# A transformer block on one core: one order of slots for all engines, or a table of turns for each engine

### What is the reference?

```python
x = _layernorm(x + L0_attn(x))            # "mixer": gated state-space scan, 4 heads of 64, state 128
x = _layernorm(x + L0_xattn(x, ctx_768))  # "cross": attention on 154 context rows, 16 heads of 8
x = _layernorm(x + L0_ffn(x))             # "choice": 2 of 8 experts per item, gelu
x = _layernorm(x + L1_attn(x))            # self-attention with a time bias, 16 heads
x = _layernorm(x + L1_xattn(x, ctx_768))  # "text": top-32 cross-attention, FiLM, FFT convolution (s4d), feed-forward
x = _layernorm(x + L1_ffn(x))             # "mixture": 2 hops, 6 experts + 2 shared, top-2 per token, rms norm
```

### What does the change do?

The hand-written slot lists (`MIXER`, `CROSS`, `CHOICE`, `SPECTRUM`, `TEXT`, `MIXTURE`) and `merged` go. A yield carries no slot any more; it only ends a piece, and many yields are added, most in front of waits, so pieces are smaller. `TURNS` holds for each kind of woven block and each engine a list of (strand, number of pieces). Strand 0 is the mixer, the spectrum or the text; strand 1 is cross and choice, the bias stage, or the mixture. What the list leaves over follows, strand 0 first. Every engine has its own list. The instructions themselves, their waits and their tiles stay as they were.

```diff
-DONE = 1 << 30
-
-
-def weave(order, *programs):
-
-    at = [next(program) for program in programs]
-    for who, slot in order:
-        while at[who] <= slot:
-            at[who] = next(programs[who], DONE)
-
-
-def merged(*slots):
-
-    marks = []
-    for who, lengths in enumerate(slots):
-        whole, upto_here = sum(lengths), 0
-        for slot, length in enumerate(lengths):
-            upto_here += length
-            marks.append((upto_here / whole, who, slot))
-    return [(who, slot) for _, who, slot in sorted(marks)]
-
-
-def run_block(nc, order, *stages):
+def weave(turns, programs):
+
+    for who, count in turns:
+        for _ in range(count):
+            next(programs[who], None)
+    for program in programs:
+        for _ in program:
+            pass
+
+
+def run_block(nc, turns, *stages):
 
     with nc.Block(no_gpsimd_drain=True) as block:
         @block.tensor
         def _(eng):
-            weave(order, *[stage["tensor"](eng) for stage in stages])
+            weave(turns.get("tensor", ()), [stage["tensor"](eng) for stage in stages])
 
         @block.scalar
         def _(eng):
-            weave(order, *[stage["scalar"](eng) for stage in stages])
+            weave(turns.get("scalar", ()), [stage["scalar"](eng) for stage in stages])
 
         @block.vector
         def _(eng):
-            weave(order, *[stage["vector"](eng) for stage in stages])
+            weave(turns.get("vector", ()), [stage["vector"](eng) for stage in stages])
 
         @block.gpsimd
         def _(eng):
-            weave(order, *[stage["gpsimd"](eng) for stage in stages])
+            weave(turns.get("gpsimd", ()), [stage["gpsimd"](eng) for stage in stages])
 
         @block.sync
         def _(eng):
-            weave(order, *[stage["sync"](eng) for stage in stages])
+            weave(turns.get("sync", ()), [stage["sync"](eng) for stage in stages])
...
-MIXER = ([("small", 4.0), ("gates", 5.0), ("dt", 5.0), ("cum", 5.0), ("theta", 4.0), ("bh", 4.0), ("rot", 6.0),
-          ("turn", 5.0), ("dif", 4.0), ("le", 3.0)]
-         + [(f"{part}{c}", us) for c in range(T) for part, us in (("B ", 2.5), ("K ", 3.5), ("G ", 2.5))]
-         + [("gated", 4.0), ("in", 3.0), ("stats", 2.5), ("apply", 2.5), ("emit", 2.0)])
-MIXER_AT = {name: i for i, (name, _) in enumerate(MIXER)}
-
-
...
         for n in range(NSTEP + 6):
-            yield CROSS_AT[f"step{n}"]
+            yield
             if n % 2 == 1 and 3 <= n < NSTEP + 2:
                 evacuate((n - 3) // 2)
             if n + 1 < NSTEP:
+                yield
                 minimum(n + 1)
...
+TURNS = {
+    "mixer": {
+        "tensor": ((1,1), (0,4), (1,4), (0,1), (1,2), (0,2), (1,2), (0,1), (1,7), (0,2), (1,5), (0,1), (1,11),
+            (0,2), (1,3), (0,1), (1,2), (0,1), (1,6), (0,1), (1,10), (0,2), (1,5), (0,1), (1,5), (0,1), (1,2),
+            (0,1), (1,2), (0,1), (1,2), (0,1), (1,5), (0,2), (1,2), (0,1), (1,5), (0,1), (1,3), (0,1), (1,2), (0,1),
+            (1,3), (0,1), (1,1), (0,2), (1,1), (0,2), (1,1), (0,2), (1,1), (0,2), (1,1), (0,1), (1,20)),
+        "scalar": ((1,5), (0,1), (1,2), (0,4), (1,2), (0,2), (1,2), (0,2), (1,2), (0,1), (1,2), (0,1), (1,8), (0,2),
+            (1,4), (0,1), (1,2), (0,1), (1,2), (0,1), (1,4), (0,1), (1,4), (0,1), (1,2), (0,1), (1,2), (0,2), (1,2),
+            (0,2), (1,2), (0,2), (1,12), (0,2), (1,6), (0,2), (1,8), (0,2), (1,5), (0,2), (1,1), (0,1), (1,10)),
+        "vector": ((1,5), (0,3), (1,8), (0,6), (1,6), (0,2), (1,2), (0,2), (1,2), (0,1), (1,1), (0,1), (1,1), (0,2),
+            (1,2), (0,1), (1,2), (0,2), (1,4), (0,1), (1,4), (0,1), (1,2), (0,1), (1,2), (0,1), (1,2), (0,1), (1,2),
+            (0,1), (1,4), (0,1), (1,4), (0,1), (1,4), (0,3), (1,2), (0,1), (1,2), (0,4), (1,4), (0,2), (1,2), (0,1),
+            (1,3), (0,1), (1,1), (0,3), (1,6), (0,3), (1,2), (0,3), (1,2), (0,1), (1,11), (0,1), (1,1), (0,1),
+            (1,1), (0,1), (1,4), (0,1), (1,4)),
+        "gpsimd": ((1,14), (0,1), (1,10), (0,1), (1,6), (0,1), (1,6), (0,1), (1,2), (0,2), (1,4), (0,2), (1,2),
+            (0,1), (1,2), (0,1), (1,2), (0,1), (1,2), (0,1), (1,2), (0,1), (1,2), (0,2), (1,2), (0,1), (1,10)),
+    },
+    "spectrum": {
+        "tensor": ((0,1), (1,37), (0,1), (1,53), (0,1), (1,2), (0,1), (1,1), (0,1), (1,19), (0,1), (1,2)),
+        "scalar": ((1,7), (0,5), (1,6), (0,1), (1,58), (0,2), (1,2), (0,7), (1,16)),
+        "vector": ((0,2), (1,3), (0,2), (1,1), (0,1), (1,1), (0,1), (1,4), (0,1), (1,4), (0,1), (1,4), (0,1), (1,2),
+            (0,2), (1,4), (0,1), (1,4), (0,1), (1,2), (0,1), (1,4), (0,1), (1,4), (0,2), (1,40), (0,1), (1,1),
+            (0,1), (1,1), (0,3), (1,1), (0,1), (1,1), (0,1), (1,3), (0,2), (1,14), (0,1), (1,2), (0,1), (1,2)),
+        "gpsimd": ((1,4), (0,1), (1,62)),
+        "sync": ((0,1), (1,3)),
+    },
+    "text": {
+        "tensor": ((0,2), (1,2), (0,5), (1,1), (0,1), (1,1), (0,3), (1,20), (0,1), (1,6), (0,1), (1,2), (0,1),
+            (1,2), (0,2), (1,1), (0,3), (1,2), (0,1), (1,2), (0,1), (1,2), (0,1), (1,4), (0,1), (1,2), (0,1), (1,5),
+            (0,1), (1,1), (0,1), (1,3), (0,1), (1,1), (0,1), (1,2), (0,1), (1,5), (0,1), (1,1), (0,1), (1,4), (0,1),
+            (1,1), (0,1), (1,1), (0,1), (1,1), (0,1), (1,1), (0,9)),
+        "scalar": ((0,2), (1,1), (0,5), (1,1), (0,1), (1,1), (0,2), (1,1), (0,1), (1,1), (0,3), (1,13), (0,1),
+            (1,1), (0,4), (1,1), (0,1), (1,1), (0,1), (1,1), (0,1), (1,5), (0,1), (1,3), (0,1), (1,1), (0,1), (1,1),
+            (0,1), (1,3), (0,1), (1,1), (0,1), (1,1), (0,1), (1,2), (0,1), (1,4), (0,1), (1,1), (0,1), (1,1), (0,2),
+            (1,1), (0,9)),
+        "vector": ((1,2), (0,5), (1,2), (0,5), (1,1), (0,4), (1,2), (0,1), (1,7), (0,1), (1,3), (0,1), (1,1), (0,7),
+            (1,2), (0,1), (1,1), (0,3), (1,2), (0,2), (1,1), (0,1), (1,1), (0,2), (1,1), (0,5), (1,1), (0,2), (1,1),
+            (0,3), (1,3), (0,1), (1,17), (0,2), (1,1), (0,1), (1,1), (0,4), (1,4), (0,3), (1,1), (0,1), (1,2),
+            (0,1), (1,3), (0,1), (1,1), (0,1), (1,1), (0,1), (1,1), (0,8)),
+        "gpsimd": ((0,1), (1,1), (0,15)),
+        "sync": ((1,1), (0,1)),
+    },
+    "start": {
+        "scalar": ((1,1), (0,34)),
+        "vector": ((0,2), (1,1), (0,1), (1,3), (0,51)),
+        "sync": ((1,1), (0,1)),
+    },
+}
...
-                run_block(nc, merged(mixer_us, cross_us), mixer_of(tiles, None, cross["read"]), cross)
+                run_block(nc, TURNS.get("mixer", {}), mixer_of(tiles, None, cross["read"]), cross)
...
-            run_block(nc, merged([us for _, us in SPECTRUM], cross_us), spectrum, cross)
+            run_block(nc, TURNS.get("spectrum", {}), spectrum, cross)
...
-        run_block(nc, merged(text_us), text_of(0, None))
+        run_block(nc, {}, text_of(0, None))
...
-            run_block(nc, merged(text_us, mixture_us + [6.0]), text_of(b, experts["read"]), experts)
+            run_block(nc, TURNS.get("text", {}), text_of(b, experts["read"]), experts)
```

More of the change, by code:

```diff
@@ L611, in tensor @@
         for h in range(2):
-            yield MIXER_AT["gated"]
+            yield
             cols = slice(h * LN_HALF, (h + 1) * LN_HALF)
+            yield
             eng.wait_ge(s["tg"], 2 * h + 2)
@@ L862 @@
 B_SEMS = (STACK_SEMS + "proj vp bo pad sc mn p rest tm tr pt ptr pv re rex rt rtb ot out " + norm_names("cx"))
-CROSS = ([("proj", 3.0), ("split", 5.0), ("first", 8.0)] + [(f"step{n}", 1.5) for n in range(NSTEP + 6)]
-         + [("ot", 2.0), ("in", 2.5), ("stats", 2.5), ("apply", 2.5), ("emit", 2.0)])
-CROSS_AT = {name: i for i, (name, _) in enumerate(CROSS)}
 def cross_tiles(nc, stack, tag):
@@ L1062, in vector @@
         eng.tensor_tensor(bo[:, :], ps[:, 2, P:P + 1], K["x0_bo"], ALU.add).then_inc(s["bo"], 1)
-        yield CROSS_AT["first"]
+        yield
         minimum(0)
         for n in range(NSTEP + 6):
-            yield CROSS_AT[f"step{n}"]
+            yield
             if n % 2 == 1 and 3 <= n < NSTEP + 2:
@@ L1107 @@
 C_SEMS = "mean logits pick pad nm ee share xb chosen w1 w2 hid g down acc"
-CHOICE = ([("mean", 3.0), ("choose", 3.0), ("weigh", 8.0)] + [(f"unit{n}", 2.2) for n in range(2 * FT + 2)]
-          + [("in", 2.5), ("stats", 2.5), ("apply", 2.5), ("emit", 2.0)])
-CHOICE_AT = {name: i for i, (name, _) in enumerate(CHOICE)}
 def choice_tiles(nc, stack, tag, cross):
@@ L1279, in program @@
             yield from one(eng)
-            for slot in two(eng):
-                yield slot + count
+            yield
+            yield from two(eng)
         return program
@@ L1464 @@
 K_SEMS = "chain args small targs iargs trig tab etab prod ks ksc kf"
-def table_slots(n):
-    return [(f"tables {n} {c}", 3.0) for c in range(3)]
-SPECTRUM = ([("dt a", 4.0), ("dt b", 4.0), ("args", 6.0)] + table_slots(0) + [("poles", 5.0), ("zeros", 5.0)]
-            + table_slots(1) + [("up 0", 3.0), ("prod 0", 3.0), ("tail 0", 1.5)]
-            + table_slots(2) + [("up 1", 3.0), ("prod 1", 3.0), ("tail 1", 1.5)]
```

(42 more changed lines are left out.)

475 lines of the change are left out of this document (278 added, 197 removed).

### Where does the old version spend its time?

How to read it: one execution, slowest core, us unless ns; L and a number is a source line. 1 busy time by engine, 2 the same in 40 slices (tenths; PEclk the granted TensorE clock), 3 DMA queues, 4 the chain that set the end, 5 groups by cost and what they waited for, 6 DMA issues and landing times. The chain is left out here.

```text
span 1800.6 us, 22911 instructions
## 1 busy us (share of the span) xinstructions
PE 1239.7 (69%) x7112; PEld 745.3 (41%) x7112; DVE 1091.6 (61%) x3528; ACT 866.2 (48%) x2157; POOL 186.4 (10%) x334
## 2 busy tenths in 40 slices
PE   4655859466868566594455596467786877778787
PEld 3533536344445344362233363343443343335332
DVE  5547459467467375495775394925765675576544
ACT  4246339474367463393753294224443632454333
POOL 2213100023000032001210000200110020002000
PEclk8667669777779578797566797678797889789888
DMA  2010010100020100112000122000000000000000
GB/s 92 7 46 1 24 52 33 28 26 1 30 78 7 47 1 24 45 40 73 27 1 25 47 86 80 1 1 14 1 1 7 14 0 0 20 0 0 6 1 6
DMA packets 35117, 44.59 MB, mean 25 GB/s; under 512 B 13874, under 2 KB 25508, under 8 KB 34614
## 3 DMA queue, kind: packets, MB, share of 16 engines
q1 hardware_dynamic: 34998, 43.18, 7.1%
HBM read 34.83 MB, written 8.34 MB: 24 GB/s over the span
## 5 line engine op out<-in xcount | busy, mean ns | idle before, releaser
L1397 ACT ACTIVATE a_p<-a_p,a_mn 128x512 f32<-128x512 f32 x192 | 136.8, 715 | 45.9 <-DVE a_mn L1426 45.7
L1426 DVE CUSTOM_DVE_ANT_0 a_p<-ps,nbias 128x512 f32<-128x512 f32 x192 | 125.8, 685 | 45.4 <-PE ps L1350 44.9
L1358 PE MATMUL ps<-k_small,a_p 128*128 128x128 f32 x768 | 121.7, 284 | 3.7 <-DVE a_pt L1326 2.5
L1358 PEld LDWEIGHTS ps<-k_small,a_p 128*128 128x128 f32 x768 | 94.2, 146 | 41.6 <-issue 16.6
L1350 PE MATMUL ps<-a_ks,a_qs 72*128 72x512 bf16 x192 | 76.9, 413 | 47.8 <-DMA a_qs<-q_parts 47.8
L2326 DVE TENSOR_TENSOR e_h<-e_h,e_g 128x512 f32<-128x512 f32 x64 | 44.0, 688 | 108.3 <-ACT e_g L2255 107.8
L1008 ACT ACTIVATE c_p<-ps,c_mn 128x154 f32<-128x154 f32 x192 | 72.7, 387 | 76.9 <-DVE c_mn L1039 75.0
L1039 DVE TENSOR_REDUCE c_mn<-ps 128x2 f32<-128x308 f32 x96 | 45.1, 475 | 89.7 <-PE ps L904 89.7
L2247 ACT ACTIVATE e_h<-ps,k_cols 128x512 f32<-128x512 f32 x64 | 44.0, 687 | 95.9 <-PE ps L2166 87.2
L904 PE MATMUL ps<-c_ks,c_qs 72*128 72x154 bf16 x192 | 35.5, 280 | 66.5 <-DMA c_qs<-cross_q_parts 31.8
L923 PE MATMUL ps<-k_small,c_p 128*128 128x128 f32 x192 | 50.0, 354 | 37.1 <-DVE c_pt L1047 32.1
(11 more groups left out here) (594 smaller groups left out, 3308.3 us busy)
## 6 DMA issues: line engine op xcount, KB each, us to landing
c_qs<-cross_q_parts SPq DMA_DIRECT2D x12, 288.0 KB
a_ks<-k_parts SPq DMA_DIRECT2D x36, 96.0 KB
a_qs<-q_parts SPq DMA_DIRECT2D x12, 288.0 KB
k_fwd<-in_fwd SPq DMA_DIRECT2D x1, 2048.0 KB, 7.5
k_inv<-in_inv SPq DMA_DIRECT2D x1, 2048.0 KB, 8.1
c_pt<-in_experts SPq DMA_DIRECT2D x6, 258.0 KB, 3.1
c_pt<-in_experts SPq DMA_DIRECT2D x6, 256.0 KB, 3.5
xin<-in_x SPq DMA_DIRECT2D x5, 256.0 KB, 5.7
```

Of the source, the lines that this page charges most:

```text
L1358: mm = eng.transpose(ps[:, 4 + n % 3, k * P:(k + 1) * P], p[:, n % 8, k * P:(k + 1) * P], K["ident"])
L1397: eng.activation(p[:, n % 8, :], p[:, n % 8, :], ACT.Exp, bias=mn[:, n:n + 1], scale=-1.0, accum_out=rs[:, t, h:h + 1]).then_inc(s["p"], 1)
L1426: eng.tensor_tensor_reduce(p[:, n % 8, :], ps[:, g, :], K["nbias"][:, at:at + S], 1.0, 3.0e38, ALU.add, ALU.min, mn[:, n:n + 1]).then_inc( ...
```

### What were the times without the change?

| | us |
|---|---|
| time, median of 3 runs (lowest, highest) | 1797.26 (1797.06, 1803.16) |
| the profiled execution, its own time | 1802.51 |
| its span, first to last instruction | 1800.6 |
| PE busy, share of the span | 1239.7 (69%) |
| DVE busy | 1091.6 (61%) |
| ACT busy | 866.2 (48%) |
| POOL busy | 186.4 (10%) |
| mean granted TensorE clock, of full speed | 0.785 |

### What happened to the run time?

New time over old: 0.9565, so faster.

| | before | after |
|---|---|---|
| median time, 4 runs each | 1800.21 us | 1722.15 us |
| range of the runs | 1797.06 to 1807.03 | 1719.92 to 1727.16 |
| ratio, 95% interval | | 0.9565 [0.9527, 0.9603] |
| span of the profiled execution | 1800.6 us | 1721.0 us |
| granted TensorE clock, mean of the span | 0.785 | 0.804 |

A forecast was written before the change was run, and what follows sets the result against it. In-order queues standing at one strand's wait were taken to bound the woven blocks. Text 24, mixer 18 and spectrum 10 make 52 us, lowered to 47 and taken from 1797: 1750 us, range 1705 to 1793.

The forecast's parts named there:

- In-order queues standing at one strand's wait bound these blocks: Seven woven blocks: no engine is full; a queue stands at one strand's wait while the other strand has work.
- The change adds or removes no arithmetic, transfer or buffer: Whole change: it only moves pieces within each queue and cuts them finer, so the work stays the same.
- what it can win is idle time: Seven woven blocks: the whole gain, 47 us, was to come from engines standing idle.
- 10 us of idle time: Spectrum's block, where VectorE idles 68 us: an estimated gain of 10 us.
- 6 us per mixer block, a fifth of VectorE's wait for scores: Three mixer blocks: 6 us each, a fifth of VectorE's 29.3 us wait for scores, 18 us in all.
- 8 us per text block, a fifth of TensorE's idle time: Three text blocks: about 8 us each, a fifth of TensorE's 37 us outside its work, 24 us in all.
- The way to the slower side: Text blocks: nine last TensorE pieces run alone, some 10 us more each; without other gains 1827 us; chance of slower 0.10.
- I take off a little less, since separate tables can put two engines out of step: Whole kernel: the summed gain of 52 us was cut to 47 us because each engine has its own list.

### Why the forecast of a gain was right and its size too small

**The main cause.** The kernel got faster mainly because its strands are cut into finer pieces, so that each in-order queue can put a short step of one strand between steps of the other. The fine pieces were also run in one order common to all engines, made by one rule: by and large, each piece is marked with the moment at which it would start if its strand ran alone. So ordered, without lists that favour any engine, the kernel took 1747.7 us against 1802.2 before (ratio 0.9708 [0.9672, 0.9744]), which is 54.6 of the 78 us. The same rule over the coarse pieces of before gave 1823.7 us (1.0131 [1.0097, 1.0165]). So the cut is worth 76 us by this rule, and 55 us against the hand-written order of before; the fine pieces in that order were not run. None of the five other arrangements tried over the coarse pieces beat the kernel before; they took 1803 to 1824 us.

The other 25 us (1747.7 to 1722.2) come with the tables, in which each engine has a list to itself. Whether some other order common to all engines would bring them too was not tried. In the profiles, which lie 18.5 us apart, the tables win 19.9 us in the spectrum's block (185.4 us against 165.5) and 9.8 from the last attention block to the end, and lose 8.9 in the three mixer blocks and 2.3 in the attention blocks. In the spectrum's block ScalarE's list holds the spectrum's sines back until the cross attention's exponentials are done and so loads tables 7 times instead of 24. The loads are not the whole of it: with the places of the fine pieces shifted at random, the block took 182.7 us with 8 loads.

**"In-order queues standing at one strand's wait bound these blocks": right.** Ahead of one minimum VectorE had run a combine and two differences in one go while finished scores waited, and TensorE stood 3.15 us and ScalarE 3.01. With the pieces cut, the minimum goes in between, at 0.47 us, and ScalarE stands 1.67. The Trainium skill, "Trainium Architecture — The Big Picture", section "Inside one NeuronCore", has each engine run its own instruction stream and meet the others only at semaphores. The runs agree: the same matmuls and the same VectorE instructions took from 1722 to 1883 us, by their order in the queues alone.

**"The change adds or removes no arithmetic, transfer or buffer", and "what it can win is idle time": the first holds, the second failed.** Matmuls (7112), VectorE instructions (3528) and transfers are the same. But TensorE's busy time fell by 32.9 of the 79.6 us between the two profiles, and ScalarE's by 21.1. TensorE's idle time alone fell by 46.7 us, and 47 had been forecast for the whole: what was missed is the busy time. That the idle time agrees so well is in part luck, as it does so for the mixer and text blocks but is 3.5 us of TensorE in the spectrum's block, for which 10 us of idle time had been counted.

ScalarE's part is that the order on it decides how often it changes its function table: in the spectrum's block 21 loads before and 7 after (107 and 93 in the whole program), at 1.283 us each. That is 18.0 us of ScalarE's time in the block, whose busy time fell from 81.83 to 62.53 us. With the coarse pieces of before and a list of its own for each engine, the block took 170.5 us with 7 loads; with coarse pieces in one order it took 179.4 with 19. The prediction had counted 10 us for this block, as a share of VectorE's idle time. It was 14.5 us, and the table loads, which the profile of before showed, were not looked at. No run changed ScalarE's list alone, so how much of the 14.5 us they are stays open.

**"6 us per mixer block, a fifth of VectorE's wait for scores": the term that was mis-sized.** It was 15.2, 13.1 and 14.1 us in the three blocks. Of these 6.5, 5.7 and 6.3 us are idle time of TensorE, about what had been forecast. The other 8.7, 7.4 and 7.8 us are its busy time, which the sum had put at nothing without a reason: the same 489 matmuls of the second block took 100.75 us before and 93.36 after, with a granted clock of 0.73 and 0.80.

The busy time goes with the clock. In the trace of before two shapes show both levels, which are the two of 1.2 and 2.4 GHz. The four small products of the scan took 0.70 us at one place of the block and 0.45 at another,

```profile
463.35 0.70 PE L607 MATMUL ps<-mix_lw,mix_raw 128*64 128x128 f32 x4
...
475.90 0.45 PE L607 MATMUL ps<-mix_lw,mix_raw 128*64 128x128 f32 x4
```

and a pair of expert products took 2.03 us at 465.31 and 1.02 at 468.05; the granted clock was 0.55 from 459.7 to 468.0 and 1.00 from 468.0 to 477.9. The Trainium skill, "TensorE: Matmul & The Clock Gate", Part 1, says that a gate gives the array the one rate or the other by how busy it has been. The trace agrees: in both kernels the first pair of expert products, behind a wait of 2.69 and 3.75 us for the weights, took 2.08 us, and the same product took 1.02 a pair after TensorE had worked without a pause. The mean clock of a block doesn't price its matmuls, since it counts idle time too: with the coarse pieces in the one order made by the rule it was 0.80 as well, and TensorE was busy for 99.63 us. What differs is how much of the busy time lies at the lower level: 51.3 us before, 42.8 in that run and 34.2 after. As an estimate from these figures, 17.1 us of work done in half the time would be 8.5 us less; 7.4 were measured.

A large part of the busy time comes from where the mixer's scan ends. In the kernel before, steps of the scan stood between the expert products at the end of the block, and this part fell from 35.2 to 26.1 us. With the scan put back there, the kernel took 1734.8 us: two of the blocks grew by 5.6 and 3.8 us, and TensorE's busy time in them by 4.9 and 4.7, its idle time by 0.8 and -0.9. With the coarse pieces and only the scan ended early, a block gained 6.2 to 7.4 us; in two of them TensorE's busy time fell by 4.9 and 8.0 us, while its idle time stayed (58.0 and 57.2 us before, 56.7 and 57.7 so). The finer cut acts mostly on idle time: by the same rule for the order, fine pieces had 6.4 and 7.8 us less of it than coarse ones in these blocks, and 2.8 and 3.7 us less busy time.

**"8 us per text block, a fifth of TensorE's idle time": right in size, for a reason that stays open.** The period of a text block fell by 7.2 us, from 160.8 to 153.6, and the stretch from the last attention block to the end, which holds all three, by 24.6 us. TensorE's idle time in it fell from 36.5 to 30.0 us, about a fifth. But the two waits that the step named didn't give it: VectorE's for the gated tile and ScalarE's for the hidden product came to 47.0 us together before and 55.0 after. What is shown is that the finer cut gives it (154.2 and 154.6 us in one common order of fine pieces, 172.1 and 170.6 by the same rule over the coarse ones). Which wait the block owes its gain to isn't settled, and so the agreement in size is luck as far as these runs show.

**The way to the slower side happened, and was outweighed.** The prediction priced it at about 10 us in each text block: the text strand's last nine TensorE pieces run after the mixture is through. The stretch from the mixture's result store to the next block's first matmul grew from 9.45 us (1382.98 to 1392.43) to 18.2 (1309.52 to 1327.68), so by 8.7. The block was 7.2 us shorter all the same; no run takes the longer tail alone away.

**"I take off a little less, since separate tables can put two engines out of step": the wrong sign for the tables.** With the fine pieces, the tables' separate lists took 25 us less than the one common order tried. The worry itself has something in it: with the coarse pieces, lists of their own made the text period 167.2 us where two common orders had 160.5 to 160.8. That places matter is right, and by more than the range allowed for: with the places of the fine pieces shifted by one or two at random, the kernel took 1883.5 us, 161 more than with the tables.

### What carries over to other kernels?

When two strands share in-order queues, first look for slots that hold several instructions of which a short one of the other strand has to wait for the whole: cutting those was worth 76 us of 1800 here at one and the same ordering rule and 55 us against the best order known for the uncut slots, while re-ordering the uncut slots won nothing in five tries. The finer pieces need good places: shifted by one or two at random they took 161 us more. Then count ScalarE's table loads by line and hold one strand's functions together in its list, as each alternation between exponentials and sines here was a load of 1.283 us (14 of them gone in one block of 180 us). Estimate a woven block from its whole length between two fixed events, and include what happens to TensorE's busy time and to the last strand's tail; single waits moved in both directions while every woven block got shorter.

### What did the runs show of the hardware?

A change of ScalarE's table costs about the load itself. In the kernel after, the last work of cross attention (L999) ends at 889.44 and the first sine starts at 890.74, 1.30 us later:

```profile
888.99 0.45 ACT L999 ACTIVATE c0z_ptr<-ps 128x128 f32<-128x128 f32 x2 [0.57 <-PE ps L920]
889.45 1.28 ACT L1545 ACT_TABLE_LOAD   x1
890.74 1.15 ACT L1545 ACTIVATE kf_uv<-kf_uv 128x512 f32<-128x512 f32 x2
```

The Trainium skill, "ScalarE: Activation LUTs", section "What ACT_TABLE_LOAD costs", gives 1283 ns for the load and 1380 ns more for a drain. The load agrees to the nanosecond (mean 1283 in every group); the drain isn't in this stretch, and the measurement decides. As an estimate from the page's two figures 14 loads fewer would be 37 us of ScalarE; by the trace they are 18.

The order of the same matmuls changed TensorE's granted clock and its busy time: 0.73 to 0.80 and 100.75 to 93.36 us over a mixer block, 0.785 to 0.804 and 32.9 us less over the program. It is not the amount of idle time alone that decides: with the coarse pieces and only the scan ended early, TensorE's idle time in a mixer block was 57.7 us where it had been 57.2, and the clock was 0.80 where it had been 0.74. Busy time of TensorE is thus no constant of the work, and a sum that takes it as fixed can come out too small.
